# A layer's routed experts: from all tokens for all experts to gathered rows, placed and fetched by indirect DMA

**Profile.** How to read it: one execution, slowest core, us unless ns; L and a number is a source line. 1 busy time by engine, 2 the same in 40 slices (tenths; PEclk the granted TensorE clock), 3 DMA queues, 4 the chain that set the end, 5 groups by cost and what they waited for, 6 DMA issues and landing times. The chain is left out here.

```text
span 2911.1 us, 34604 instructions
## 1 busy us (share of the span) xinstructions
PE 2506.9 (86%) x11485; PEld 1154.4 (40%) x11485; DVE 1829.9 (63%) x3418; ACT 1338.9 (46%) x2064; POOL 472.9 (16%) x654
## 2 busy tenths in 40 slices
PE   5999989999599967997988788879979887885998
PEld 3333353333344433434444433534344444334433
DVE  5676766777333365784755557357847555575798
ACT  3654545544144433574554627335745546271221
POOL 0000000000000033241322213232413222130000
PEclk9999999999599988998999899989989999997999
DMA  1000000000111123221212030232212120302342
GB/s 57 1 1 1 1 0 1 1 1 1 48 44 65 38 56 96 68 57 40 71 51 72 16 91 22 55 91 68 57 41 73 50 71 16 98 16 57 76 101 72
DMA packets 120968, 133.61 MB, mean 46 GB/s; under 512 B 27288, under 2 KB 93504, under 8 KB 117568
## 3 DMA queue, kind: packets, MB, share of 16 engines
q1 hardware_dynamic: 120816, 131.67, 16.7%
HBM read 50.57 MB, written 9.76 MB: 21 GB/s over the span
## 5 line engine op out<-in xcount | busy, mean ns | idle before, releaser
L1424 ACT ACTIVATE work<-work 128x1024 f32<-128x1024 f32 (+24 forms) x304 | 281.2, 932 | 511.9 <-DVE work L1509 510.8
L1509 DVE TENSOR_TENSOR work<-ps,hid_tab 128x512 f32<-128x512 f32 (+30 forms) x768 | 352.7, 510 | 206.0 <-PE ps L1355 203.8
L1469 POOL TENSOR_TENSOR arena<-arena,score_tab 128x512 f32<-128x512 f32 (+27 forms) x384 | 361.1, 942 | 590.4 <-PE ps L1355 590.4
L1355 PE MATMUL ps<-arena,kron 64*128 64x512 f32 (+24 forms) x1216 | 322.9, 611 | 117.7 <-DMA arena<-xT 75.0
L563 ACT ACTIVATE ca_p<-ca_s,exp_shift 128x1024 f32<-128x1024 f32 x256 | 271.4, 1110 | 251.7 <-PE ca_s L506 251.6
L1365 PE MATMUL ps<-work,kron 128*64 128x512 f32 (+24 forms) x1216 | 307.8, 585 | 41.8 <-DVE mx L1519 31.3
L1341 PE MATMUL ps<-kT,qs 128*128 128x512 f32 (+7 forms) x768 | 300.4, 518 | 8.4 <-DVE stage L1489 4.4
L575 DVE TENSOR_TENSOR ca_acc<-ca_acc,ca_p 128x1024 f32<-128x1024 f32 x192 | 233.1, 1214 | 72.5 <-ACT ca_p L563 65.7
L506 PE MATMUL ca_s<-qT,kT 64*128 64x512 f32 x1024 | 259.6, 627 | 3.6 <-PEq L65 3.6
L517 PE MATMUL ca_o<-ca_p,V 128*64 128x512 f32 x1024 | 247.5, 605 | 0.0
L1380 PE MATMUL ps<-ident,arena 128*128 128x128 f32 x1152 | 207.2, 307 | 33.8 <-ACT arena L1436 19.7
(11 more groups left out here) (242 smaller groups left out, 3243.7 us busy)
## 6 DMA issues: line engine op xcount, KB each, us to landing
arena<-stage SPq DMA_DIRECT2D x80, 256.0 KB, 3.5
arena<-xT SPq DMA_DIRECT2D x80, 256.0 KB, 3.5
wb<-expert_weights SPq DMA_DIRECT2D x32, 512.0 KB, 6.3
wb<-expert_weights SPq DMA_DIRECT2D x8, 1024.0 KB, 6.2
queries<-arena SPq DMA_DIRECT2D x16, 512.0 KB, 3.5
stage<-queries SPq DMA_DIRECT2D x14, 512.0 KB, 4.3
w<-L_ffn_W SPq DMA_DIRECT2D x16, 256.0 KB, 3.7
arena<-stage SPq DMA_DIRECT2D x16, 224.0 KB, 3.1
```

The costliest lines, as they stand in the source:

```text
L1355: last = nc.tensor.matmul(hp(m, a)[:, 0:groups * w].rearrange("p (g w) -> p g w", g=groups), kron1[half, :], F(n)[half, :, :], start=True, ...
L1424: nc.scalar.activation(h2, h2, ACT.Gelu).then_inc(gelu_made, 1)
L1469: last = nc.gpsimd.tensor_tensor(f, f, score_tab[:, start:start + w], op=ALU.add)
L1509: last = nc.vector.tensor_tensor(hs(n)[:, a * BANK + i * w:a * BANK + i * w + w], hp(m, a)[:, i * w:i * w + w], hid_tab[:, start:start + w ...
```

**Starting point.**

| what | value |
|---|---|
| time, median of 3 runs | 2911.24 us (2909.57 to 2912.83) |
| the profiled execution's own time | 2913.18 us |
| its span in the profile | 2911.1 us |
| TensorE busy | 2506.9 us, 86% |
| VectorE busy | 1829.9 us, 63% |
| ScalarE busy | 1338.9 us, 46% |
| GpSimd busy | 472.9 us, 16% |
| mean granted TensorE clock | 0.927 of full speed |

**Reference program.**

```python
def _moe(x, Wr, W1, b1, W2, b2):            # x [2, 1024, 128], TOPK 2, E 8
    capacity = max(1, int(T * 1.25 / E))    # 320
    xt = x.reshape(T, D)
    probs_full = jax.nn.softmax(xt @ Wr, axis=-1)
    topv, topi = jax.lax.top_k(probs_full, TOPK)
    topv = topv / jnp.sum(topv, axis=-1, keepdims=True)
    onehot = jax.nn.one_hot(topi, E, dtype=x.dtype)
    rank = jnp.cumsum(onehot, axis=0)
    keep = (rank <= capacity).astype(x.dtype) * onehot
    w = jnp.einsum('tk,tke->te', topv, keep)
    h = jax.nn.gelu(jnp.einsum('td,edf->etf', xt, W1) + b1[:, None, :], approximate=False)
    y = jnp.einsum('etf,efd->etd', h, W2) + b2[:, None, :]
    out = jnp.einsum('te,etd->td', w, y)
    return out.reshape(Bsz, Sl, D)
...
h = _layernorm(x, axis=-1) * (1 + cb) + sb
x = x + gb * _L0_ffn_ref(h, ...)
```

**Change tried.** The router now also works out a place for each token and choice: the expert's number times 320 plus the token's rank there. Tokens are turned back to rows. GpSimd writes them with 16 indirect DMAs per choice, of 128 rows each, to their places in DRAM; a row without room goes to a place of its own behind the experts' places. SyncE loads the places of a choice in two halves, TensorE turns them, and each of the 16 pairs of choice and expert does its hidden layer for 320 rows and the way down in three parts of 128 rows (the last two overlap by 64). Results go to DRAM, and GpSimd fetches them in token order with 16 indirect DMAs per choice; VectorE applies weight and gate and adds them to X. All experts' weights are loaded in one piece during the layer norm, and the places are zeroed during the first layer's attention setup.

```diff
-def route_first(core, xT, wts_dram, ident, tri, ones):
+HALF0 = E0 * CAP0
...
+    def load(self, sp, ins, router_in, experts_in):
+        nc = sp
+        sp.dma_start(self.Wr[:, :], ins["L0_ffn_Wr"]).then_inc(router_in, 16)
+        sp.dma_start(self.rev[:, :], ins["const_rev"].to_broadcast([P, E0])).then_inc(router_in, 16)
+        sp.dma_start(self.reset[:, :], ins["const_reset"][:, 0:E0 * TT].to_broadcast([P, E0 * TT])).then_inc(router_in, 16)
+        sp.dma_start(self.trash[:, :], ins["const_trash"]).then_inc(router_in, 16)
+        sp.dma_start(self.W1[:, :, :], ins["L0_ffn_W1"].rearrange("e p f -> p e f")).then_inc(experts_in, 16)
+        sp.dma_start(self.W2[:, :, :], ins["L0_ffn_W2"].rearrange("e (c p) d -> p (e c) d", p=P)).then_inc(experts_in, 16)
+        sp.dma_start(self.b2[:, :], ins["L0_ffn_b2"].rearrange("(a e) d -> a (e d)", a=1).to_broadcast([P, E0 * D])).then_inc(experts_in, 16)
+
+
+def first_experts(core, X, xT, ident, tri, ones, gate_fm, m0, slot_x, slot_y, router_in, experts_in, slots_zeroed, loads):
...
+    FC, GRING, NB, NC = F0 // P, 8, HALF0 // BANK, HALF0 // P
+    NU = TOP0 * E0
+
+    need = [-(-((n % E0 + 1) * CAP0) // BANK) + NB * (n // E0) for n in range(NU)]
...
+        Z = [core.psum(c, "z", BANK) for _ in range(2)]
+        Hp = [core.psum(c, "hp", CAP0) for _ in range(2)]
+        Yp = [core.psum(c, "yp", 3 * D) for _ in range(2)]
...
+            for k in range(TOP0):
+                sp.wait_ge(scattered[k], 16 * TT)
+                for i in range(2):
+                    at, n = i * NC // 2, NC // 2
+                    sp.dma_start(xs[k][:, at:at + n, :],
+                                 slot_x[k][at * P:(at + n) * P, :].rearrange("(c p) d -> p c d", p=P)).then_inc(xs_in[2 * k + i], 16)
+            for n in range(NU):
+                k, at = n // E0, n % E0 * CAP0
+                sp.wait_ge(y_copied, n + 1)
+                sp.dma_start(slot_y[k][at:at + 2 * P, :].rearrange("(c p) d -> p c d", p=P), ys[n][:, 0:2, :]).then_inc(y_stored[k], 16)
+                sp.dma_start(slot_y[k][at + 2 * P:at + CAP0, :], ys[n][3 * P - CAP0:P, 2, :]).then_inc(y_stored[k], 16)
+            loads(sp)
+
+        @block.gpsimd
+        def _(pool):
+            pool.wait_ge(slots_zeroed, 16 * TOP0)
+            pool.wait_ge(rows_made, TT // 4)
+            for k in range(TOP0):
+                pool.wait_ge(index_made, k + 1)
+                for t in range(TT):
+                    nc.gpsimd.indirect_dma_start(slot_x[k], bass.IndirectOffsetOnAxis(ap=give[k][:, t:t + 1], axis=0),
+                                                 rows[:, t, :], None).then_inc(scattered[k], 16)
+            for k in range(TOP0):
+                pool.wait_ge(y_stored[k], 32 * E0)
+                for t in range(TT):
+                    nc.gpsimd.indirect_dma_start(yg[k][:, t, :], None, slot_y[k],
+                                                 bass.IndirectOffsetOnAxis(ap=take[k][:, t:t + 1], axis=0)).then_inc(
+                        y1_in[t // 4] if k else y0_in, 16)
...
-            pe.wait_ge(loaded, 48)
+            pe.wait_ge(router_in, 64)
             for t in range(TT):
-                last = nc.tensor.matmul(psl[:, t * E0:(t + 1) * E0], xT[:, t * P:(t + 1) * P], Wr[:, :],
+                last = nc.tensor.matmul(psl[:, t * E0:(t + 1) * E0], xT[:, t * P:(t + 1) * P], m0.Wr[:, :],
                                         start=(t == 0), stop=True, skip_group_check=True)
             last.then_inc(logits_made, 1)
-            pe.wait_ge(pick_made, 2)
-            nc.tensor.matmul(psc[:, :], tri[:, :], flat(OH), start=True, stop=True)
-            nc.tensor.matmul(pst[:, :], ones[:, :], flat(OH), start=True, stop=True).then_inc(counts_made, 1)
-            pe.wait_ge(w_made, 1)
-            for t in range(TT):
-                last = nc.tensor.transpose(psw[0:E0, t * P:(t + 1) * P], w[:, t, :], ident[:, :])
-                if t % 4 == 3:
-                    last.then_inc(wT_made, 1)
...
+            for i in range(TT // 4):
+                if i >= 2:
+                    pe.wait_ge(rows_made, i - 1)
+                for j in range(4):
+                    at = (4 * i + j) * P
+                    last = nc.tensor.transpose(Z[i % 2][:, j * P:(j + 1) * P], xT[:, at:at + P], ident[:, :])
+                last.then_inc(back_made, 1)
...
+            for k in range(TOP0):
+                pe.wait_ge(pick_made, k + 1)
+                nc.tensor.matmul(psc[:, k * W:(k + 1) * W], tri[:, :], flat(OH, k), start=(k == 0), stop=True, skip_group_check=True)
+                nc.tensor.matmul(psc[:, (2 + k) * W:(3 + k) * W], ones[:, :], flat(OH, k), start=False, stop=True,
+                                 skip_group_check=True).then_inc(counts_made, 1)
+
+            def turn(i):
+                k, j = divmod(i, NB)
+                pe.wait_ge(xs_in[2 * k + (4 * j + 3) // (NC // 2)], 16)
+                if i < 2:
+                    pe.wait_ge(rows_made, TT // 4)
+                    pe.wait_ge(gate_rows_made, 1)
+                else:
+                    pe.wait_ge(turned_out, i - 1)
+                for a in range(4):
+                    last = nc.tensor.transpose(Z[i % 2][:, a * P:(a + 1) * P], xs[k][:, 4 * j + a, :], ident[:, :])
+                last.then_inc(turned, 1)
+
+            def hidden(n, f):
+                k, x = divmod(n, E0)
+                u = n * FC + f
+                if u >= 2:
+                    pe.wait_ge(g_made, u - 1)
+                nc.tensor.matmul(Hp[u % 2][:, :], m0.W1[:, x, f * P:(f + 1) * P], xsT[k][:, x * CAP0:(x + 1) * CAP0],
+                                 start=True, stop=True).then_inc(h_made, 1)
+
+            def down(n, part):
+                x = n % E0
+                pe.wait_ge(g_made, (n + 1) * FC)
+                if n >= 2:
+                    pe.wait_ge(y_copied, n - 1)
+                at = min(part * P, CAP0 - P)
+                for f in range(FC):
+                    last = nc.tensor.matmul(Yp[n % 2][:, part * D:(part + 1) * D], G[(n * FC + f) % GRING][:, at:at + P],
+                                            m0.W2[:, x * FC + f, :], start=(f == 0), stop=(f == FC - 1), skip_group_check=True)
+                if part == 2:
+                    last.then_inc(y_made, 1)
+
+            pe.wait_ge(experts_in, 48)
...
+            for n in range(NU + 1):
+                while made < need[min(n + 1, NU - 1)]:
+                    turn(made)
+                    made += 1
+                if n < NU:
+                    pe.wait_ge(turned_out, need[n])
+                for f in range(FC):
+                    if n < NU:
+                        hidden(n, f)
+                    if n >= 1 and f >= 1:
...
+            act.wait_ge(b1_in, 16)
+            for u in range(NU * FC):
+                n, f = divmod(u, FC)
+                act.wait_ge(h_made, u + 1)
+                if n >= 2:
+                    act.wait_ge(y_made, n - 1)
+                nc.scalar.activation(G[u % GRING][:, :], Hp[u % 2][:, :], ACT.Gelu, bias=m0.b1[:, n % E0, f:f + 1]).then_inc(g_made, 1)
...
+            def place_rows(k):
+                dve.wait_ge(counts_made, k + 1)
+                then(nc.vector.tensor_copy(flat(TO, k), psc[:, (2 + k) * W:(3 + k) * W]))
+                then(nc.vector.tensor_tensor_scan(flat(RK, k), m0.reset[:, :], flat(TO, k), 0.0, op0=ALU.mult, op1=ALU.add))
+                then(nc.vector.tensor_tensor(flat(RK, k), flat(RK, k), flat(TO, k), op=ALU.subtract))
+                then(nc.vector.tensor_tensor(flat(RK, k), flat(RK, k), psc[:, k * W:(k + 1) * W], op=ALU.add))
+                then(nc.vector.tensor_tensor(flat(RK, k), flat(RK, k), flat(OH, k), op=ALU.mult))
+                then(nc.vector.tensor_reduce(rank[k][:, :], RK[:, k * E0:(k + 1) * E0, :].rearrange("p e t -> p t e"), axis=AX.X, op=ALU.add))
+                then(nc.vector.tensor_scalar(keep[k][:, :], rank[k][:, :], float(CAP0), None, op0=ALU.is_le))
+
...
+                nc.vector.sem_inc(index_made, 1)
+
+            choose(0)
+            then(nc.vector.scalar_tensor_tensor(p[:, :, :], pick(0), -2.0, p[:, :, :], op0=ALU.mult, op1=ALU.add))
+            place_rows(0)
+            choose(1)
+            place_rows(1)
...
-def experts_first(core, X, xT, wts_dram, ident, gate_fm, loads):
...
-                    n = (2 * i + s) * U
-                    for k in range(U):
-                        j = k // FC
-                        dve.wait_ge(g_made, n + k + 1 + RING)
-                        nc.vector.tensor_tensor(G[k % RING][:, :], G[k % RING][:, :], WB[s][:, j * BANK:(j + 1) * BANK],
-                                                op=ALU.mult).then_inc(gw_made, 1)
...
+            dve.wait_ge(experts_in, 48)
+            made = 0
+            for n in range(NU + 1):
+                while made < need[min(n + 1, NU - 1)]:
+                    k, j = divmod(made, NB)
+                    dve.wait_ge(turned, made + 1)
```

(181 more changed lines are left out.)

50 lines of the change are left out of this document (28 added, 22 removed).

**Effect.** Faster: a run takes 3.9% less time than it did.

The kernel got faster: 2798.63 us, the median of 4 runs (2796.2 to 2801.53), against 2912.03 us before (4 runs, 2909.57 to 2913.29). The ratio is 0.9614, with a 95% interval from 0.9598 to 0.9629: 113.4 us less. The prediction was 2814 us, in a range from 2778 to 2870.

A forecast was written before the change was run, and what follows sets the result against it. TensorE bounds the first layer's experts. Places at 772, scatter 26, landing 3.5, load back 3.5, turning 2, experts 88, then store, gather, landing and mixing end at 930 against 1027.5: 97 us saved, 2814 us, 8 in 10 between 2778 and 2870.

The forecast's parts named there:

- Columns at 0.87 ns each: First layer's experts on TensorE: columns cut from 262,144 to 95,232, 83 us at the old rate, 88 us with a low clock.
- Places ready near 772 us: Router before the experts: logits start near 752.5, 7 us of logits and 12 us of VectorE, first places near 772.
- The price of an indirect DMA: GpSimd's indirect DMAs of 128 rows: 1.6 us each, estimated between 0.42 and 3.5 us; 16 before the experts, 16 behind.
- The second scatter and the first gather beside the matmuls: Of 64 indirect DMAs, all but the first choice's scatter and the second choice's gather run beside the matmuls.
- The tail of 35 us: Behind the experts, from 895 to 930: store 3.5, gather 26, landing 3.5, last mixing 2.5 us.
- Landing and load back before the experts: Between first scatter and turning, before the experts: landing 3.5 us and load back 3.5 us.
- Slower, at 5 us for each indirect DMA: GpSimd writes row addresses in software, about 5 us per DMA; last gather at 1075, 2959 us; chance of slower 0.07.

**Why the prediction was right.**

The kernel became 113.4 us faster because TensorE, which bounded the first layer's experts (busy for 224.4 of their 228 us, with VectorE at 88.0 and ScalarE at 92.4), has 95,232 columns to work through in place of 262,144. The experts' matmuls took 85.4 us in place of 228.2 us, 142.8 us less. That it is the number of columns, and not the other parts of the change, is shown by a run of the old kernel in which only the number of expert tiles was cut, to 98,304 columns: 2767.8 us, 143.2 us less than before.

Some 32 us of that went into placing and fetching rows. The path to the first expert matmul grew from 42.3 to 49.3 us, and the path behind the last one from 5.1 to 29.9 us. With plain DMAs of SyncE in place of GpSimd's indirect ones, and the table loads for the next layer moved out of the way, the kernel took 2767.3 us, 31.4 us less than the changed kernel. The trip through DRAM was still made in that run, so it is not the trip that costs most of the 32 us. What costs it is in the main GpSimd's issue of 16 DMAs in a row, 20.1 us before the experts and 20.4 us behind them by the trace. That run replaced the kind of DMA, the issuing engine and the number (four in place of 16) together, so the runs don't show which of the three a cheaper way would have to change. A part of the 31.4 us is also the loads that were moved: with the indirect DMAs kept, moving these and one load before the experts gave 2790.9 us, which the noise doesn't separate from the changed kernel, though the trace shows the last gathers landing 3.0 us sooner.

Point by point:

- **Columns at 0.87 ns each: right.** The prediction took 83 us at the old rate and 88 us with a low clock at the start. Measured were 85.4 us, with a granted clock of 0.54 from 800 to 810 us and 1.00 behind. Three parts of 128 rows and weights for each short pass hardly slowed the rate: at a clock of 1.00 an expert's 5,632 columns took 4.83 us, 0.86 ns each, against 0.84 ns at that clock before (four passes of 512 columns in 1.72 us).
- **Places ready near 772 us: right, by luck, since two errors nearly cancel.** The first scatter began at 772.9. The logits began at 755.8 and not at 752.5, since the block could not begin while SyncE needed 11.8 us to issue a broadcast load behind 4 MB of weights; with this load issued later, the logits began 0.7 us after their input was ready in place of 3.4 us. VectorE's part, taken as 12 us, was 10.2 us.
- **The price of an indirect DMA: the step that was mis-sized.** "I take 1.6 us, an estimate between these" was a choice between 0.42 and 3.5 us, read from plain DMAs; no row priced an indirect one, so that it came this near is in part luck. One takes 0.96 us, and the next begins 0.30 us later: a pitch of 1.26 us. Over the 32 DMAs on the path that is 32 x 0.34 = 11 us, most of the 15.4 us by which the forecast was too high. A run with 64 rows in each scatter in place of 128 had a pitch of 1.19 us, so the number of DMAs sets the price and not that of the rows. The Trainium skill, in "DMA: Bandwidth & Descriptors", section "Anatomy of one DMA — SWDGE (gpsimd) path", calls descriptor generation small and says that many can be emitted before it shows; the 0.07 us for 64 rows agree. Its fit for a whole DMA, 2.0 us plus the bytes at 436 GB/s, gives 2.15 us for 64 KB, an estimate from that page; the trace has a median of 2.2 us from issue to landing for the scatters and 2.5 us for the gathers.
- **The second scatter and the first gather beside the matmuls: right.** The second scatter was issued until 813 us, while the first choice's matmuls ran, and TensorE didn't wait for its rows; the first choice's results were there when VectorE came to mix them.
- **The tail of 35 us: 29.9 us.** Store 3.1, issue of gathers 20.4, landing 4.6, mixing 1.9. The landing was taken as 3.5: the last gathers ran while two table loads of 576 KB each moved. With those loads moved, the last mixing began 2.5 us after the last gather's start in place of 5.5 us.
- **Landing and load back before the experts: 1.3 and 5.4 us, each taken as 3.5.** From the end of the last scatter to the issue of the load it was 1.3 us. The load took longer; it is 640 KB twice, where the row it was taken from has 256 KB. The two misses nearly cancel.
- **Slower, at 5 us for each indirect DMA: did not happen**; the pitch was 1.26 us. The 5 us stood on no row.

The mechanism and the signs of all terms were right; the sum was 13 us too high at the last addition (930 against 917.0), 11 of them by the price of the indirect DMAs.

**What to carry to other kernels.**

Where TensorE is the bound, columns that are not needed are worth their full rate, and moving rows to save them pays as long as the moves in front of the first matmul and behind the last stay short. Count indirect DMAs on GpSimd by their number: here a scatter cost 1.26 us with 128 rows of 512 bytes and 1.19 us with 64, so the rows of one DMA are nearly free. When an end of a stage moves closer, look at what else is issued there: with plain DMAs in place of the indirect ones the last addition came 34.7 us earlier, but VectorE then stood for 12.7 us, until SyncE had issued a queue of small loads; with these moved it stood for 0.7 us.

**What the runs showed of the hardware.**

The time of an indirect scatter on GpSimd hardly depends on its rows: 0.96 us for 128 and 0.89 us for 64. A gather of 128 rows took 0.94 us.

SyncE's issue isn't always short. The broadcast of 0.5 MB took 11.78 us to issue behind 4 MB of loads, where most issues took about 0.42 us; when it was issued some 11 us later it took 4.3 us. A block didn't end before its last issue, so this time came onto the path: that issue ended at 754.9 us and the next block's first matmul began at 755.8, though its input was ready at 752.4.

Loads that SyncE issues can delay GpSimd's DMAs: the last gathers were there 5.5 us after the last one's start with SyncE's two table loads beside them, and 2.5 us without. The Trainium skill, in "DMA: Bandwidth & Descriptors", section "Issuing engines are not separate DMA queues", says that all issuing engines share the same DMA engines; the trace agrees. It also says that spreading DMAs over engines saves only the time of issuing them, usually small beside the DMA itself. Here one issue took 0.42 us, but SyncE's 46 table loads took 21 us to issue, and with plain DMAs in place of the indirect ones the next layer norm waited 12.7 us for them.
